# A cross-attention and feed-forward layer: the last token group's normalized input, built from x handed in transposed

### What does this kernel compute?

```python
def _layernorm(x, axis=-1, eps=1e-05):
    m = jnp.mean(x, axis=axis, keepdims=True)
    v = jnp.var(x, axis=axis, keepdims=True)
    return (x - m) / jnp.sqrt(v + eps)

def attention(latents, context, Wq, Wk, Wv, Wo):      # 32 heads of 128, 4 groups of keys and values
    hidden_states = concatenate([context, latents], axis=1)
    q, k, v = latents @ Wq, hidden_states @ Wk, hidden_states @ Wv
    attn = softmax(q k^T / sqrt(128))
    return (attn v) @ Wo

x = x + attention(_layernorm(x), ctx_4096, Wq, Wk, Wv, Wo)
x = x + ffn(_layernorm(x), c1_w, c2_w, w1, w2t)
```

### What does the change do?

In group 3 the transposed pieces are loaded by DMA from a second, transposed copy of x, which is handed in beside x. The statistics of its rows are still taken from x loaded by rows (now with four consecutive tokens on a partition). Means and inverse roots are stored to DRAM, read back onto all partitions, and VectorE subtracts and multiplies block by block (two pieces) in the transposed layout. Group 2 keeps its transposes. The semaphores of the token loads are shared by two pieces from piece 2 on, in all groups that load tokens, and the two of the identity become one.

```diff
+        self.x_runs = x.rearrange("(t p r) d -> t p r d", r=TC, p=P)
+        self.xT_tiles = xT.rearrange("(c p) (t n) -> t c p n", p=P, t=NT)
+        self.norm = n.at(AT_KEPT + 3072, "norm", [P, 2, 2, TC])
-        self.c_loaded = [n.sem(f"c_loaded{i}") for i in range(6)]
+        self.c_loaded = [n.sem(f"c_loaded{i}") for i in range(5)]
+    def piece_loaded(self, engine, e, i):
+        engine.wait_ge(self.c_loaded[i if i < 2 else 1 + i // 2], (16 if i < 2 else 32) * [1, 2, None, 3][e])
+    def norm_of(self, tile, which):
+        return self.x_in[:, tile % 2, which]
+    def rstd_of(self, tile):
+        return self.rstd[:, tile % 2] if tile < 2 else self.norm[:, tile % 2, 1]
-    def load_context(self, sp, e, i):
+    def load_tokens(self, sp, e, i):
         self.xf_free(sp, e, i)
         sp.dma_start(self.xf[:, i // 2, i % 2],
-                     self.c_tiles[2 * self.PAIR[e] + i // 4, i % 4]).then_inc(self.c_loaded[i if i < 4 else 2 + i // 2], 16)
+                     (self.xT_tiles if self.KIND[e] else self.c_tiles)[2 * self.PAIR[e] + i // 4, i % 4]).then_inc(self.c_loaded[i if i < 2 else 1 + i // 2], 16)
+    def store_norm(self, sp, tile):
+        sp.wait_ge(self.rstd_step, self.ROOT_STEPS * (tile + 1))
+        sp.dma_start(self.norm_d[tile - 2].rearrange("k (p r) -> p k r", r=TC), self.norm[:, tile % 2]
+                     ).then_inc(self.norm_stored, 16)
+    def load_norm(self, sp, tile):
+        sp.wait_ge(self.norm_stored, 16 * (tile - 1))
+        sp.dma_start(self.x_in[:, tile % 2, 0:2], self.norm_d[tile - 2].partition_broadcast(P)
+                     ).then_inc(self.x_loaded[tile % 2], 16)
...
     def plain_high_act(self, act, e, i):
         to = self.plain(e, i // 2)
         if self.KIND[e] == 0:
-            act.wait_ge(self.c_loaded[i if i < 4 else 2 + i // 2], (16 if i < 4 else 32) * (e + 1))
+            self.piece_loaded(act, e, i)
+        elif e == 2:
+            act.wait_ge(self.xT_copied, i + 1)
         else:
-            act.wait_ge(self.xT_copied, 8 * (e - 2) + i + 1)
+            act.wait_ge(self.norm_step, 2 * (i // 2 + 1))
...
+    def normalize_block(self, dve, block):
+        tile = 2 + block // 2
+        for i in range(2):
+            self.piece_loaded(dve, 3, 2 * block + i)
+        dve.wait_ge(self.x_loaded[tile % 2], 48)
+        x = self.xf[:, block]
+        mean, rstd = [self.norm_of(tile, which).unsqueeze(1).to_broadcast([P, 2, TT]) for which in range(2)]
+        self.nc.vector.tensor_tensor(x, x, mean, ALU.subtract).then_inc(self.norm_step, 1)
+        dve.wait_ge(self.norm_step, 2 * block + 1)
+        self.nc.vector.tensor_tensor(x, x, rstd, ALU.mult).then_inc(self.norm_step, 1)
...
-                    if e == 2 and job - pr.FIRST_JOB[2] in (0, 1):
-                        pr.load_x(sp, 2 + job - pr.FIRST_JOB[2])
+                    if e == 2:
+                        number = job - pr.FIRST_JOB[2]
+                        if number in (0, 1):
+                            pr.load_x(sp, 2 + number)
+                        if number in (3, 5):
+                            pr.load_norm(sp, 1 + number // 2)
+                        if number - 3 in range(8):
+                            pr.load_tokens(sp, 3, number - 3)
...
+                    if e == 2 and job - pr.FIRST_JOB[2] in (2, 4):
+                        pr.store_norm(sp, 1 + (job - pr.FIRST_JOB[2]) // 2)
...
-                if pr.KIND[e]:
+                if e == 2:
                     pr.copy_xT(act, e, i)
...
                     if at_job in (2, 4):
                         tile = 1 + at_job // 2
+                        pr.copy_mean(dve, tile)
                         pr.invert(dve, tile)
-                        for r in range(TC):
-                            pr.normalize(dve, tile, r)
+                    if at_job in (5, 7, 9, 11):
+                        pr.normalize_block(dve, (at_job - 5) // 2)
                     pr.add_c22(dve, job)
...
-                    lat = e in (1, 2)
+                    lat = e == 1
```

More of the change, by code:

```diff
@@ L87, in inverse_root, with set_identity @@
     dve.wait_ge(done, before + 4)
-def set_identity(nc, pool, ident, ident_set, ident_done):
-    nc.gpsimd.memset(ident[:], 1.0).then_inc(ident_set, 1)
-    pool.wait_ge(ident_set, 1)
+def set_identity(nc, pool, ident, ident_step):
+    nc.gpsimd.memset(ident[:], 1.0).then_inc(ident_step, 1)
+    pool.wait_ge(ident_step, 1)
     nc.gpsimd.affine_select(out=ident[:], in_=ident[:], compare_op=ALU.is_equal, fill=0.0, base=0,
-                            pattern=[[-1, P]], channel_multiplier=1).then_inc(ident_done, 1)
+                            pattern=[[-1, P]], channel_multiplier=1).then_inc(ident_step, 1)
 class Shared:
@@ L101, in __init__ @@
         self.ident = n.at(AT_KEPT, "ident", [P, P])
-        self.ident_set = n.sem("ident_set")
-        self.ident_done = n.sem("ident_done")
+        self.ident_step = n.sem("ident_step")
         self.x1_stored = n.sem("x1_stored")
@@ L321, in invert @@
         inverse_root(self.nc, dve, self.var[:, at], self.std[:, at], self.guess[:, at], self.step[:, at],
-                     self.rstd[:, at], self.rstd_step, self.ROOT_STEPS * tile)
+                     self.rstd_of(tile), self.rstd_step, self.ROOT_STEPS * tile)
     def normalize(self, dve, tile, r):
@@ L429, with __init__ @@
     V_OUT = 4
-    def __init__(self, nc, stack, shared, banks, x, ctxT, w_pairs, wv, q_d, k_d, v_d):
+    def __init__(self, nc, stack, shared, banks, x, xT, ctxT, w_pairs, wv, q_d, k_d, v_d, norm_d):
         n = Names(nc, stack, "pr")
@@ L435, in __init__ @@
         self.x_tiles = x.rearrange("(t r p) d -> t p r d", r=TC, p=P)
+        self.x_runs = x.rearrange("(t p r) d -> t p r d", r=TC, p=P)
+        self.norm_d = norm_d
         self.c_tiles = ctxT.rearrange("(c p) (t n) -> t c p n", p=P, t=NT)
+        self.xT_tiles = xT.rearrange("(c p) (t n) -> t c p n", p=P, t=NT)
         self.low = n.at(0, "even", [P, 4, 2, 2, TT], F32R)
@@ L452, in __init__ @@
         self.wv_low = n.sem("wv_low")
-        self.c_loaded = [n.sem(f"c_loaded{i}") for i in range(6)]
+        self.c_loaded = [n.sem(f"c_loaded{i}") for i in range(5)]
         self.x_loaded = [n.sem(f"x_loaded{i}") for i in range(2)]
         self.product_semaphores(n)
+        self.norm_stored = n.sem("norm_stored")
+        self.norm_step = n.sem("norm_step")
         self.first_low = n.sem("first_low")
@@ L512, in load_x @@
             sp.wait_ge(self.xT_done, 4 * (tile - 1))
-        sp.dma_start(self.x_in[:, tile % 2], self.x_tiles[tile]).then_inc(self.x_loaded[tile % 2], 16)
+        sp.dma_start(self.x_in[:, tile % 2], (self.x_tiles if tile < 2 else self.x_runs)[tile]
+                     ).then_inc(self.x_loaded[tile % 2], 16)
[6 more added lines that the diff above has]
+        sp.dma_start(self.x_in[:, tile % 2, 0:2], self.norm_d[tile - 2].partition_broadcast(P)
+                     ).then_inc(self.x_loaded[tile % 2], 16)
     def load_wv(self, queue, c):
@@ L584, in plain_low_dve, with copy_mean @@
                                      ALU.subtract).then_inc(self.first_low, 1)
+    def copy_mean(self, dve, tile):
+        dve.wait_ge(self.meanvar_done, tile + 1)
+        self.nc.vector.tensor_copy(self.norm[:, tile % 2, 0], self.meanvar[:, tile % 2, :, 0])
+    def normalize_block(self, dve, block):
[8 more added lines that the diff above has]
+        self.nc.vector.tensor_tensor(x, x, rstd, ALU.mult).then_inc(self.norm_step, 1)
     def low_wv(self, dve, c):
@@ L907, in times_v @@
         if k == 0:
-            pe.wait_ge(self.project.xT_copied, 16)
+            pe.wait_ge(self.project.xT_copied, 8)
         wait(pe, self.o_low, k)
@@ L1048, in rows_of, with rstd_of @@
         return self.rows[tile]
+    def rstd_of(self, tile):
+        return self.rstd[:, tile % 2]
     def tile_of(self, e, i):
@@ L1069, in load_c1 @@
     def load_c1(self, sp):
-        sp.wait_ge(self.attend.project.xT_done, 16)
+        sp.wait_ge(self.attend.project.norm_step, 8)
         sp.dma_start(self.c1_raw[:], self.c1).then_inc(self.c_in, 16)
@@ L1388, in down, with layer @@
                 last.then_inc(self.acc_done, 1)
-def layer(nc, shared, x, ctxT, w_pairs, wv, wo, c1, c2, w1_pairs, w2, q_d, k_d, v_d, x1_d, h_d, out):
+def layer(nc, shared, x, xT, ctxT, w_pairs, wv, wo, c1, c2, w1_pairs, w2, q_d, k_d, v_d, norm_d, x1_d, h_d, out):
     with ExitStack() as stack:
@@ L1394, in layer @@
         banks = [n.ps(f"{i}") for i in range(8)]
-        pr = Project(nc, stack, shared, banks, x, ctxT, w_pairs, wv, q_d, k_d, v_d)
+        pr = Project(nc, stack, shared, banks, x, xT, ctxT, w_pairs, wv, q_d, k_d, v_d, norm_d)
         at = Attend(nc, stack, shared, pr, banks, x, wo, q_d, k_d, v_d, x1_d)
@@ L1467, in _ @@
             for i in range(4):
-                pr.load_context(sp, 0, i)
+                pr.load_tokens(sp, 0, i)
             for i in range(4, 8):
-                pr.load_context(sp, 0, i)
+                pr.load_tokens(sp, 0, i)
```

(16 more changed lines are left out.)

### What did one profiled run look like?

The page is one execution under the profiler, slowest core; times in us unless marked ns, Lnnn a source line. Parts: engine busy times, 40 slices in busy tenths (PEclk is TensorE's granted clock), DMA queues, the critical chain, the costliest instruction groups (busy, mean ns, idle before and its releaser), DMA issues.

```text
span 1443.4 us, 21793 instructions
## 1 busy us (share of the span) xinstructions
PE 1423.5 (99%) x7045; PEld 1181.1 (82%) x7060; DVE 908.8 (63%) x1658; ACT 784.7 (54%) x2017; POOL 486.8 (34%) x446
## 2 busy tenths in 40 slices
PE   8999999999999999999999999999999999999999
PEld 6888888888888888888888888888887877778776
DVE  7645534525546566667666766677668777787764
ACT  5554455434446576666666666666665433544321
POOL 3572344604342033233333333333324224113320
PEclk9999999999999999999999999999999999999999
DMA  7436434445653555445444445555431669435763
GB/s 258 172 117 212 161 148 173 160 150 190 218 189 119 193 165 169 146 143 172 143 163 127 166 137 164 163 171 167 143 96 67 209 206 270 160 111 189 231 199 102
DMA packets 135151, 239.60 MB, mean 166 GB/s; under 512 B 38784, under 2 KB 55168, under 8 KB 134528
## 3 DMA queue, kind: packets, MB, share of 16 engines
q1 hardware_dynamic: 133888, 232.95, 49.1%
q10 hardware_dynamic: 1152, 5.24, 0.9%
HBM read 157.42 MB, written 73.40 MB: 160 GB/s over the span
## 4 chain that ended last, share of the span: by engine, by line
PE 94%; DVE 3%; issue 1%; ACT 1%; DMA 1%; SPq 0%; ACTq 0%; another core or an unknown queue 0%; DVEq 0%
PE bank L74 27%; PE bank L76 27%; PE bank L75 27%; PE bank L885 8%; PE bank L897 4%; PE bank L1356 1%; PE bank L1369 1%; DMA pr_xf<-ctxT 1%; DVE ff_xf L236 1%; PE bank L1334 0%; PE bank L621 0%; DVE ff_ops L289 0%; DVE ff_hid L1286 0%; DVE ff_x_res L1301 0%; ACT ff_used_s L1226 0%
## 5 line engine op out<-in xcount | busy, mean ns | idle before, releaser
L760 POOL TENSOR_TENSOR at_wo_s<-at_wo_raw,at_wo_s 128x512 fp32r<-128x512 f32 x128 | 165.1, 1290 | 427.3 <-ACT at_wo_s L805 427.3
L788 ACT ACTIVATE at_e<-bank,at_negmax 128x128 f32<-128x128 f32 x512 | 181.6, 367 | 168.6 <-DVE at_negmax L839 168.5
L74 PE MATMUL bank<-at_wo_s,at_o 128*128 128x512 f32 x512 | 221.7, 433 | 0.3 <-DVE at_o L831 0.3
L76 PE MATMUL bank<-at_wo_s,at_o 128*128 128x512 f32 x512 | 201.9, 394 | 0.0
L75 PE MATMUL bank<-at_wo_s,at_o 128*128 128x512 f32 x512 | 200.4, 391 | 0.0
L347 DVE SCALAR_TENSOR_TENSOR pr_qo<-bank,pr_qo 128x512 f32<-128x512 f32 x120 | 82.6, 688 | 175.7 <-PE bank L76 96.8
L268 ACT ACTIVATE pr_qo<-bank 128x512 f32<-128x512 f32 x160 | 95.6, 598 | 172.3 <-PE bank L76 171.1
L74 PE MATMUL bank<-pr_odd,pr_wop 128*128 128x512 f32 x400 | 158.5, 396 | 0.2 <-ACT pr_qo L268 0.2
L76 PE MATMUL bank<-pr_odd,pr_wop 128*128 128x512 f32 x400 | 156.0, 390 | 0.0
L75 PE MATMUL bank<-pr_odd,pr_wop 128*128 128x512 f32 x400 | 155.8, 389 | 0.0
L831 DVE TENSOR_TENSOR at_o<-bank,at_o 128x512 fp32r<-128x512 f32 x128 | 88.5, 692 | 87.9 <-ACT at_o L779 87.9
(11 more groups left out here) (146 smaller groups left out, 3296.2 us busy)
## 6 DMA issues: line engine op xcount, KB each, us to landing
q_d<-pr_qo SPq DMA_DIRECT2D x64, 512.0 KB, 2.6
at_q<-q_d SPq DMA_DIRECT2D x64, 512.0 KB, 3.5
at_wo_raw<-wo SPq DMA_DIRECT2D x128, 256.0 KB, 2.6
pr_wraw<-w_pairs SPq DMA_DIRECT2D x40, 512.0 KB, 3.3
h_d<-ff_ho SPq DMA_DIRECT2D x28, 512.0 KB, 2.9
ff_hid<-h_d SPq DMA_DIRECT2D x56, 256.0 KB, 3.6
v_d<-pr_vo SPq DMA_DIRECT2D x32, 256.0 KB, 2.0
k_d<-pr_qo SPq DMA_DIRECT2D x16, 512.0 KB, 3.0
```

Source lines behind the costliest of these rows:

```text
L74: nc.tensor.matmul(out, sh, mh, start=start, stop=False, skip_group_check=read_between)
L76: return nc.tensor.matmul(out, sl, mh, start=False, stop=stop, skip_group_check=read_between)
L760: self.nc.gpsimd.tensor_tensor(to[:, 1], self.wo_raw[:, number % 2], to[:, 0], ALU.subtract).then_inc(self.wo_low, 1)
L788: last = self.nc.scalar.activation(self.e[:, i], self.s_ps[:, i * KEYS:(i + 1) * KEYS], ACT.Exp, bias=self.negmax[:, i:i + 1], accum_out=s ...
```

### How long did it take before?

| what | before |
| --- | --- |
| median of 3 runs | 1445.74 us (1445.51 to 1445.82) |
| the profiled execution: own time, span | 1445.16 us, 1443.4 us |
| TensorE matmul (PE) busy | 1423.5 us, 99% of the span |
| VectorE (DVE), ScalarE (ACT), GpSimd (POOL) busy | 908.8, 784.7, 486.8 us |
| chain that ended last | PE 94%, DVE 3%, ScalarE, DMA and issue 1% each |
| transposes of x (line 621) | 64, of 138 ns weight load and 272 ns matmul (medians) |
| waits of TensorE from 5 to 140 us | 6.8 us at the start, 0.9 us in all besides |
| DMA | 239.60 MB, mean 166 GB/s |

### What happened to the run time?

Change in run time: -0.16%.

| what | before | after |
| --- | --- | --- |
| median of 20 runs, taken together | 1446.02 us (1444.72 to 1449.97) | 1444.43 us (1441.63 to 1446.18) |
| ratio to before, 95% interval | | 0.9984 (0.9978 to 0.9990) |
| the profiled execution: own time, span | 1445.16 us, 1443.4 us | 1444.42 us, 1442.7 us |
| mean granted clock of TensorE in it | 1.000 | 0.999 |

What follows compares the result with a forecast made beforehand. The prediction took TensorE to bound the stage that changes; eight pieces at 0.48 us give 3.8 us, and 1445.7 - 3.8 = 1441.9 us, with a range from 1440.9 to 1443.4.

Steps and rivals of the forecast that it cites:

- the bound: TensorE bounds the changed stage; its matmuls leave no idle gap in the second query group, so removed slots shorten the run.
- the price of a piece: Four transposes on TensorE in one job cost 0.48 us; eight such pieces removed give 3.8 us.
- the added work: VectorE's four blocks of two 128x1024 operations, about 2.5 us each, fit the 3.18 us gap before the c22 addition.
- the strongest case for the other side: VectorE broadcast operations exceed 1.27 us, c22 addition late, third product waits; over 1 us lost per block, about 1446 us.
- The later release of a token piece at the start: At the start one token piece waits for its neighbour's landing; expected hidden while TensorE works on the first chunks.
- the step from the stage to the end: Slots removed from TensorE's stream in the second query group shorten the whole run by 3.8 us, without new TensorE waits.

### Why was the prediction wrong?

The prediction was 1441.9 us, 3.8 us below before, with a range of 1440.9 to 1443.4; measured were 1444.43 us, 1.6 us below before (1446.02 us as the median of 20 runs; the prediction started from 1445.7).

**The main cause.** The change takes 3.7 to 3.8 us out of TensorE's stream, and about half of it is given back at the end, in the feed-forward part. There DMA transposes (16, four for each of four tiles) turn marks of the chosen scores, and TensorE's mask matmuls wait for them to land. With the eight transposes of the second and fourth tile left out of both kernels, the changed one was 3.53 us faster (1438.96 against 1442.49 us); as they are, 1.6 us by the medians and 2.3 us by the ratio.

**Right: the bound and the price of a piece.** A piece, four transposes on TensorE, was priced at 0.48 us from the job's period, eight pieces at 3.8 us. After the change the job takes 9.52 us instead of 9.99, the product right behind the place of the last piece starts 3.70 us earlier, and the lead stays at 3.82 to 3.84 us up to the feed-forward part.

**Right in its outcome: the added work is hidden.** Two VectorE operations a block were put at 2.5 us in a gap of 3.18 us ahead of the c22 addition, which reads a product out of PSUM. The gap was read from a job that still had its piece; without one it is 2.71 us. The blocks took 2.4 us, but the first took 3.4 us, and its c22 addition came 1.0 us late. That was the sign given for the strongest case for the other side, slow broadcast operations, but the next step of that case, TensorE waiting for the addition, did not follow: TensorE had no idle time from 160 to 260 us. The later release of a token piece at the start was hidden in the two profiles: ScalarE took the third piece at 10.41 us instead of 9.32, and the thirteenth matmul started at 11.14 us instead of 11.29. That it costs nothing in other executions is not shown, as the first 150 us differ by up to 1.8 us between profiles.

**Wrong: the step from the stage to the end.** "Anything taken out of its stream there should shorten the run by the slots it held" and "I expect no new wait on TensorE" were checked for the projections only, and the 3.8 us were then subtracted from the whole time. In the kernel before TensorE already stood idle for 2.04 us at the second tile's first mask and for 1.56 us at the fourth's, waiting for landings. Such a wait may swallow a lead, and what lies behind it gains only as much as the landing does. In the profiles the lead went from 3.84 us to 2.74 behind the fifth transpose, which landed 6.69 us after its issue instead of 5.18, and to 1.82 at the second tile's first mask, where the idle time grew to 2.95 us.

**Wrong by leaving it out: the clock.** Behind those 2.95 us TensorE ran at half its clock for 3.4 us, which cost 1.56 us more; behind 2.04 us before it did not. Over the executions this is a matter of how often. On one chip 8 of 11 of the changed kernel had a mean clock of 0.999 or less (median 1445.3 us) against 8 of 27 of the kernel before (1448.3 us), which is 3.0 us apart. Those with 1.000 had medians of 1441.8 us (three executions only) and 1446.0 us, 4.2 us apart. Among the twenty executions of the result, ten of the changed kernel had 1.000 and a median of 1443.1 us, and ten had less and 1445.4 us, so the 4.2 us are not firm. This split cannot price the clock by itself either, since in the profiles the clock fell behind the longer waits (2.50, 2.74, 2.95 and 3.52 us), so it also sorts by landings. The better test is ten filler matmuls in that idle time: with them the clock was kept in 20 of 21 executions of the two kernels, and these were still only 1.94 us apart. This points to the later landings for most of what is missing between the two medians, and to the clock for the smaller part.

**How far the later landings are explained.** The twelve transfers that the change adds move every later transpose to another place in SyncE's queue. Shown is that added transfers change the length of the first four transposes' issues (1.56 to 1.70 us or 2.03 to 2.09): four more small stores turned the pattern over in both kernels. Not shown is that this makes the landings late. The first four landed no later with the longer issues (4.76 to 5.64 us after their start in the changed kernel, 4.85 to 5.45 in the other). With the four stores the kernel before was slower, 1448.49 against 1446.21 us, but there only the eighth transpose landed later (5.78 us after its issue, not 5.07), and the fifth did not (4.98 and 5.18). In the changed kernel the same stores won the fifth back and lost at the eighth, and the time stayed (1444.88 against 1445.24 us). Why these two land later in the changed kernel stays open.

### What carries over to other kernels?

A gain on the bounding engine reaches the end only if no wait for a landing stands between: list the waits of that engine up to the last instruction, also far from the change, and count each one that ends by DMA as a place that can swallow the lead. Idle time of a matmul stream costs more than its length when the clock falls behind it (1.56 us more behind 2.95 us here), so an engine that comes 1 us earlier to a landing may end later than the sum says. Added transfers can change later ones in their queue that nobody touched; compare their issues, and above all their landings, before and after.

### What did the runs show of the hardware?

- A DMA transpose of the same shape took 1.56 to 1.70 us or 2.03 to 2.09 us to issue on SyncE in the first tile (one of 36 took 3.86), by the transfers ahead of it in the queue: twelve more turned the pattern over, four more did so, and sixteen more left it as it was. A period of eight transfers fits these first four, but not the third tile's, where the pattern (1.95 to 1.98 or 2.01 to 2.03 us, but for four outliers of 2.17 to 2.79) stayed when four transposes ahead were left out of either kernel; no run shows what it is in the queue that has the period. The Trainium skill, "DMA: Bandwidth & Descriptors", section "Queues, rings and completion order", says that all transfers issued by SyncE share one row of rings; the trace agrees in so far as one queue carries nearly all packets of the profile (135,104 of 136,366).
- Four stores of 64 KB, to DRAM that nobody reads and over 900 us ahead of the place that they disturb, made the kernel before 2.3 us slower by the medians (ratio 1.0009, 1.0000 to 1.0018). In the profile, 2.76 us longer than that without them, 1.56 us of this is TensorE's clock at half behind a wait that grew from 2.04 to 2.74 us.
- 2.43 us of useless matmuls in an idle stretch made the kernel before 1.2 us faster by its median (1446.78 against 1447.96 us; the ratio's interval, 0.9986 to 1.0004, reaches 1). All 11 executions with them had a mean clock of 1.000, against 10 of 20 without.
